# Four-layer convolution network on one core: two reorderings of the matrix engine's work in the deformable loop

## The chip, the cores and the metric

The kernel runs on one core of a Trainium2 chip. The metric is device time in microseconds for one launch. Three executions of the kernel before took 4596.94, 4607.04 and 4609.71 us; the median, 4607.04 us, is the time before.

## The reference, cut to what matters

The reference puts an image batch (8 images, 32 channels, 128 x 128) through four residual layers: a spectral convolution, a graph convolution, a deformable convolution and an averaged-kernel convolution. Only the deformable one is touched. Its core is this:

```python
def dsc_axis(x, offset, weight, axis):       # nine taps k for each pixel, offset along one axis
    ...
    s = grid_sample_zeros(x, ix, iy)         # linear interpolation at pixel + offset[k]
    return jnp.einsum('bchwk,ock->bohw', s, weight)
out_x = dsc_axis(x, offset_x, dscx_w, 'x')
out_y = dsc_axis(x, offset_y, dscy_w, 'y')
```

## The kernel before, in words

`deformable` replaces the gather by matrix products. A sampled line is the sum over all source columns of "how far the sampling point lies past this column, cut to 0..1" (the matrix T) times "what the tap's weight makes of the step from this column to the next" (the matrix Zs). So each of 512 line groups (`ST` = 16 half images x 32; one group is four lines of 128 pixels) needs nine 128 x 512 matrices T, one for each tap, and the products `Zs`, and then sums nine products.

One turn n of the matrix engine's loop (L1695 to L1722) works on two line groups at once: it applies group n and prepares the later ones. Its work has these names:

- a **spread** (`spread`, L1625) is a matmul of 7 or 10 rows by 512 columns that lays a tap's sampling points over the 128 source columns in PSUM. Taps are stored at four partition bases (`GROUPS`, L1323): taps 4, 5, 6 at row group 0 (partitions 0 to 9), taps 7, 8 at row group 1 (from 32), taps 0, 1 at row group 2 (from 64), taps 2, 3 at row group 3 (from 96). Taps 4, 5 and 6 have ten rows, the others seven.
- **ScalarE's spreads** (`fill_scalar`) are two taps into `ps_a`: taps 0 and 2 for i = 0, taps 4 and 7 for i = 1. ScalarE reads them in `rise` (L1534); GpSimd cuts them at 1 (`clip`, L1480).
- **VectorE's spreads** (`fill_vector`) are two taps into `ps_d`: taps 1 and 3 for i = 0, taps 5 and 8 for i = 1. VectorE reads them in `pair` (L1554).
- the **single spread** (`fill_single`) is tap 6 into `ps_s`, read by VectorE in `single` (L1560).
- the **z products** (`make_z`, L1658) are two f32 products of 32 rows by 288 columns into `ps_z`: row groups 0 and 1 for i = 0, row groups 2 and 3 for i = 1. ScalarE copies them to `Zs` in `read_z` (L1540). Each product shows as two matmul records.
- `apply` (L1677) sums taps into `ps_o`, with all 128 rows: taps 1, 3, 0, 2 in the first call (`half`), and taps 6, 5, 8, 4, 7 in the second (`applied`). `apply_first` (L1687) adds the first column's part. VectorE reads `ps_o` in `read_o` (L1568, L1572).

The order of one turn of the matrix engine, written out by hand: first `apply` with `apply_first`; the **first bracket** (the second halves of group n+1: single, scalar, z, vector); in 64 turns `turn(n)` (four transposes, L1671) and in 15 others `make_first` (L1665), both of which write `ps_s` and so wait until VectorE has read the single spread of n+1; second `apply`; the **second bracket** (first halves of group n+2: scalar, z, vector).

Each PSUM buffer is single. `fill_scalar(n, i)` waits for the preceding `rise`, `fill_vector(n, i)` for the preceding `pair`, `make_z(n, i)` for the preceding `read_z` (all one half step back), `fill_single(n)` for `single(n-1)`. ScalarE's own order is rise 0, read_z 0, rise 1, read_z 1. VectorE's is pair 0, single, pair 1, read_o, and in some turns `keep` (L1580) and `stats` (L1591).

Of the kernel before, what the change touches and what calls it, by code (L numbers as in the profile page):

```python
# [1315 lines left out]
def deformable(nc, sems, images, GS, up, off, edge, z0d, wt, uy, u, st):  # L1316
# [8 lines left out]
    with Stage(nc, sems, "df") as s:  # L1325
# [25 lines left out]
        def place(n):  # L1351
            hh, j = divmod(n, LINES)
            return hh // 2, hh % 2, hh, j

        def slot(tap):
            return (SCALAR[0] + VECTOR[0] + SCALAR[1] + VECTOR[1] + (SINGLE,)).index(tap)

        def turn_due(n):

            b, a, hh, j = place(n)  # L1360
            return j % 4 == 0 and (j > 0 and a == 0 or j == 0 and a == 1)

        def turns(n):

            return sum(turn_due(m) for m in range(n + 1))
# [5 lines left out]
        def first_due(n):  # L1371
            return 0 <= n and place(n)[3] == 21 and place(n)[2] + 1 < NH

        with s.block() as block:
# [242 lines left out]
            @block.tensor  # L1617
            def _(pe):
                def spread(n, tap, out):
                    b, a, hh, j = place(n)  # L1620
                    if j % QL == 0:
                        pe.wait_ge(q_in[j // QL], 128 * (hh + 1))
                    g, taps = next((32 * i, t) for i, t in enumerate(GROUPS) if tap in t)
                    r = slice(g, g + 1 + 3 * len(taps))
                    return pe.matmul(out, wt["sel"][r, taps.index(tap), :], ixv[r, :, P * j:P * j + P], start=True, stop=True)  # L1625

                def fill_scalar(n, i):
                    if 2 * n + i:
                        pe.wait_ge(a_read, 2 * n + i)
                    for x, tap in enumerate(SCALAR[i]):  # L1630
                        mm = spread(n, tap, ps_a[:, 512 * x:512 * x + 512])
                    mm.then_inc(a_full, 1)

                def fill_vector(n, i):
                    if 2 * n + i:
                        pe.wait_ge(d_read, 2 * n + i)
                    for x, tap in enumerate(VECTOR[i]):
                        mm = spread(n, tap, ps_d[:, 512 * x:512 * x + 512])
                    mm.then_inc(d_full, 1)

                def fill_single(n):
                    if n:
                        pe.wait_ge(s_read, n)
                    if n >= 2 and turn_due(n - 2):
                        pe.wait_ge(kept, turns(n - 2))
                    if n >= 2 and first_due(n - 2):
                        pe.wait_ge(first_read, place(n - 2)[2] + 2)
                    spread(n, SINGLE, ps_s[:]).then_inc(s_full, 1)

                def make_z(n, i):  # L1650
                    b, a, hh, j = place(n)
                    if j == 0 and i == 0:
                        pe.wait_ge(prep, 11 * (hh + 1))
                    if 2 * n + i:
                        pe.wait_ge(z_read, 2 * n + i)
                    for x in range(2):
                        r = slice(32 * (2 * i + x), 32 * (2 * i + x) + 32)
                        mm = pe.matmul(ps_z[:, x, 0:N9], X[a][r, P * j:P * j + P], WZ[r, a, :], start=True, stop=True)  # L1658
                    mm.then_inc(z_full, 1)

                def make_first(hh):
                    pe.wait_ge(prep, 11 * hh + 2)
                    for q in range(4):
                        r = slice(32 * q, 32 * q + 32)
                        mm = pe.matmul(ps_s[r, 0:N9], X0[r, hh % 2, :], WZ[r, hh % 2, :], start=True, stop=True, tile_position=(32 * q, 32 * q))  # L1665
                    mm.then_inc(first, 1)

                def turn(n):
                    pe.wait_ge(o_read, n)
                    for i in range(4):  # L1670
                        mm = pe.transpose(ps_s[:, P * i:P * i + P], XO[:, (n - 4 + i) % 8], wt["eye"][:])  # L1671
                    mm.then_inc(turned, 1)

                def apply(n, taps, start, stop):
                    for i, k in enumerate(taps):
                        for q in range(4):
                            mm = pe.matmul(ps_o[32 * q:32 * q + 32, 0:P], Zs[:, n % 2, q, 32 * k:32 * k + 32],  # L1677
                                           T[:, n % 2, slot(k), P * q:P * q + P],
                                           start=(start and i == 0), stop=(stop and i == len(taps) - 1))
                    return mm  # L1680

                def apply_first(n):
                    b, a, hh, j = place(n)
                    if j % QL == 0:
                        pe.wait_ge(z0_in[j // QL], 64 * (hh + 1))
                    for q in range(4):
                        pe.matmul(ps_o[32 * q:32 * q + 32, 0:P], Z0[:, P * j + 32 * q:P * j + 32 * q + 32], E[:, P * j:P * j + P],  # L1687
                                  start=False, stop=False)

                make_first(0)  # L1690
                pe.wait_ge(first_read, 1)
                fill_scalar(0, 0)
                fill_vector(0, 0)
                make_z(0, 0)
                for n in range(-1, ST):  # L1695
                    if n >= 0:
                        pe.wait_ge(o_read, n)
                        pe.wait_ge(z_read, 2 * n + 2)
                        pe.wait_ge(d_read, 2 * n + 1)
                        pe.wait_ge(clipped, 2 * n + 1)  # L1700
                        apply(n, VECTOR[0] + SCALAR[0], True, False).then_inc(half, 1)
                        apply_first(n)
                    if n + 1 < ST:
                        fill_single(n + 1)
                        fill_scalar(n + 1, 1)
                        make_z(n + 1, 1)
                        fill_vector(n + 1, 1)
                    if n >= 0:
                        if turn_due(n) or first_due(n):
                            pe.wait_ge(s_read, n + 2)  # L1710
                        if turn_due(n):
                            turn(n)
                        if first_due(n):
                            make_first(place(n)[2] + 1)
                        pe.wait_ge(s_read, n + 1)
                        pe.wait_ge(d_read, 2 * n + 2)
                        pe.wait_ge(clipped, 2 * n + 2)
                        apply(n, (SINGLE,) + VECTOR[1] + SCALAR[1], False, True).then_inc(applied, 1)
                    if n + 2 < ST:
                        fill_scalar(n + 2, 0)  # L1720
                        make_z(n + 2, 0)
                        fill_vector(n + 2, 0)  # L1722


def dft_constants():
# [186 lines left out]
```

## Time and profile before

| what | value |
|---|---|
| time, median of three runs | 4607.04 us (4596.94 to 4609.71) |
| span of the profiled execution, first to last instruction | 4604.2 us |
| TensorE matmul busy, whole span | 3668.1 us (80%) |
| VectorE busy | 2682.9 us (58%) |
| ScalarE busy | 2207.5 us (48%) |
| GpSimd busy | 1498.2 us (33%) |
| deformable loop, first single read to last | 1925.6 to 4129.3 us |

No separate time is listed for the profiled execution itself; its span lies 2.8 us under the median and within the three runs. A timeline row gives the start in us, the duration in us, the engine (PE is a matmul, PEld a weight load), the line, the operation, and in brackets how long the engine had been idle and what ended that. A matmul's duration is modelled, so two rows on PE can overlap. A row with x2 merges two instructions.

### The profile page before, as it was taken

The numbers are of one execution on the slowest core, as the hardware profiler recorded it, in microseconds if no ns is written. First come the engines' busy times: TensorE is split into PE (matmuls) and PEld (weight loads), VectorE is DVE, ScalarE is ACT, GpSimd is POOL, SyncE is SP. The second block draws the span as 40 slices with busy tenths as digits, with TensorE's granted clock in tenths as the row PEclk, the third lists the DMA queues.
The fourth block names the chain that finished last, engine by engine and source line by source line (L and its number), as shares of the span: only waits on it lengthen the run. The fifth ranks groups of instructions, "written<-read, shape, count | busy, mean of one in ns | idle before, by whom it ended". The sixth has DMA issues, their size and how long they took to land. (4 is left out here: it accounts for less than half of the span.)

```text
span 4604.2 us, 149152 instructions
## 1 busy us (share of the span) xinstructions
PE 3668.1 (80%) x61379; PEld 2265.0 (49%) x61379; DVE 2682.9 (58%) x4293; ACT 2207.5 (48%) x2870; POOL 1498.2 (33%) x1462
## 2 busy tenths in 40 slices
PE   7824478236999967299999999999999999990388
PEld 5723445222333322166666666666666666660133
DVE  5305556342333346377778787787878778774311
ACT  5600024221222244177777777777777777762111
POOL 0022200010000023156556565555656556550000
PEclk9956679557999978599999999999999999995699
DMA  3286589997877666212122122212212121119766
GB/s 94 64 175 191 151 180 247 276 287 194 223 220 210 195 232 240 71 45 84 50 72 60 48 70 58 71 53 73 59 43 83 52 74 56 45 46 324 190 187 172
DMA packets 812724, 606.14 MB, mean 132 GB/s; under 512 B 67785, under 2 KB 737097, under 8 KB 803693
## 3 DMA queue, kind: packets, MB, share of 16 engines
q1 hardware_dynamic: 652424, 442.79, 36.3%
q10 hardware_dynamic: 149776, 121.84, 8.7%
q0 software_dynamic: 9984, 33.56, 2.2%
q8 instruction: 430, 7.05, 0.6%
q14 instruction: 110, 0.89, 0.1%
HBM read 383.31 MB, written 214.70 MB: 130 GB/s over the span
## 5 line engine op out<-in xcount | busy, mean ns | idle before, releaser
L1554 DVE TENSOR_SCALAR df_t<-df_d 128x1024 f32<-128x1024 f32 x1024 | 1248.3, 1219 | 258.5 <-PE df_d L1625 255.4
L1534 ACT ACTIVATE df_t<-df_a 128x1024 f32<-128x1024 f32 x1024 | 1049.3, 1025 | 683.7 <-PE df_a L1625 683.7
L1480 POOL TENSOR_SCALAR df_t<-df_t 128x1024 f32<-128x1024 f32 x1024 | 1067.0, 1042 | 922.8 <-ACT df_t L1534 922.8
L1677 PE MATMUL df_o<-df_t,df_zs 128*32 128x128 f32 x36864 | 1220.4, 276 | 0.5 <-DVE df_u L1572 0.5
L1677 PEld LDWEIGHTS df_o<-df_t,df_zs 128*32 128x32 f32 x36864 | 945.2, 110 | 393.6 <-issue 355.6
L1658 PE MATMUL df_z<-df_wz,df_x 32*128 32x288 f32 x4096 | 774.7, 454 | 6.1 <-POOL df_x L1500 5.8
L1540 ACT ACTIVATE df_zs<-df_z 128x576 f32<-128x576 f32 x1024 | 660.7, 645 | 7.3 <-PE df_z L1658 7.3
L1625 PE MATMUL df_a<-df_ix,net_sel 7*128 7x512 bf16 (+1 forms) x2048 | 504.1, 383 | 0.6 <-DVE df_zt L1587 0.6
L1625 PE MATMUL df_d<-df_ix,net_sel 7*128 7x512 bf16 (+1 forms) x2048 | 491.2, 379 | 0.0
L1560 DVE TENSOR_SCALAR df_t<-df_s 128x512 f32<-128x512 f32 x512 | 354.2, 692 | 140.4 <-PE df_s L1625 140.4
L1658 PEld LDWEIGHTS df_z<-df_wz,df_x 32*128 32x128 f32 x4096 | 307.4, 183 | 87.6 <-ACT df_zs L1540 66.7
L1093 POOL CAST of_parts<-of_t_r 128x512 bf16<-128x512 f32 x64 | 64.4, 1006 | 712.6 <-DVE of_t_r L1107 712.6
L976 PE MATMUL dc_c<-dc_x,early_LX 128*64 128x512 f32 x768 | 190.7, 629 | 55.6 <-DVE dc_xt L950 55.6
L1184 PE MATMUL lc_c<-lc_xn,net_L 128*64 128x512 f32 x768 | 190.0, 628 | 56.4 <-DVE lc_x L1161 38.8
L955 DVE BATCH_NORM_STATS2 early_sty<-dc_o 128x512 f32 x64 | 44.4, 694 | 285.4 <-ACT dc_o L993 285.4
L1687 PE MATMUL df_o<-df_e,df_z 128*32 128x128 f32 x4096 | 205.9, 273 | 3.6 <-DMA df_z<-first 3.6
L1625 PE MATMUL df_s<-df_ix,net_sel 10*128 10x512 bf16 x512 | 197.5, 386 | 0.0
L1084 PE MATMUL of_f<-of_hi,early_PW 128*128 128x512 f32 x256 | 140.2, 674 | 54.7 <-DVE of_t_r L1107 36.6
L887 PE MATMUL r_t<-net_eye,r_x 128*128 128x128 f32 x256 | 57.7, 419 | 155.3 <-ACT r_xt L827 79.1
L1154 DVE TENSOR_SCALAR lc_xn<-lc_x,net_GS 128x2048 f32<-128x2048 f32 x32 | 43.1, 1346 | 235.6 <-DMA lc_x<-x 193.5
L976 PE MATMUL dc_c<-dc_x,early_LP 128*64 128x512 f32 x768 | 178.5, 594 | 0.0
L976 PE MATMUL dc_c<-dc_xt,early_LY 128*64 128x512 f32 x768 | 177.8, 592 | 0.0
(224 smaller groups left out, 4222.8 us busy)
## 6 DMA issues: line engine op xcount, KB each, us to landing
r_x<-x SPq DMA_DIRECT2D x64, 512.0 KB, 14.2
x<-r_x ACTq DMA_DIRECT2D x64, 512.0 KB, 11.3
gc_x<-x SPq DMA_DIRECT2D x240, 128.0 KB, 5.1
dc_x<-x SPq DMA_DIRECT2D x240, 128.0 KB, 3.2
dc_xt<-x_2t SPq DMA_DIRECT2D x240, 128.0 KB, 4.6
lc_x<-x SPq DMA_DIRECT2D x112, 256.0 KB, 4.6
fw_x<-in_x SPq DMA_DIRECT2D x32, 512.0 KB, 6.7
iv_x<-in_x SPq DMA_DIRECT2D x64, 256.0 KB, 4.7
```

The lines of the kernel that those rows point to most:

```text
L976: mm = pe.matmul(bank[64 * t:64 * t + 64, :], wt[w_][:, d, :], t_[:, k, t:R2:2, d:d + W], start=(d == 0), stop=(d == 2))
L1084: pe.matmul(ps_f[n % NB][:], wt["PW"][:, m, :], HI[:, b % 2, m, 512 * c:512 * c + 512], start=(m == 0), stop=False)
L1184: mm = pe.matmul(bank[64 * t:64 * t + 64, :], w, line, start=(d == 0), stop=(d == 3))
L1480: g.tensor_scalar(t, t, 1.0, 0.0, ALU.min, ALU.max).then_inc(clipped, 1)
L1534: act.activation(t, ps_a[:], ACT.Relu).then_inc(a_read, 1)
L1540: act.activation(Zs[:, n % 2, 2 * i:2 * i + 2, :], ps_z[:, :, 0:N9], ACT.Copy).then_inc(z_read, 1)
L1554: v.tensor_scalar(t, ps_d[:], 0.0, 1.0, ALU.max, ALU.min).then_inc(d_read, 1)
L1560: v.tensor_scalar(T[:, n % 2, 8], ps_s[:], 0.0, 1.0, ALU.max, ALU.min).then_inc(s_read, 1)
L1625: return pe.matmul(out, wt["sel"][r, taps.index(tap), :], ixv[r, :, P * j:P * j + P], start=True, stop=True)
L1658: mm = pe.matmul(ps_z[:, x, 0:N9], X[a][r, P * j:P * j + P], WZ[r, a, :], start=True, stop=True)
L1677: mm = pe.matmul(ps_o[32 * q:32 * q + 32, 0:P], Zs[:, n % 2, q, 32 * k:32 * k + 32], T[:, n % 2, slot(k), P * q:P * q + P], start=(start a ...
L1687: pe.matmul(ps_o[32 * q:32 * q + 32, 0:P], Z0[:, P * j + 32 * q:P * j + 32 * q + 32], E[:, P * j:P * j + P], start=False, stop=False)
```

## The change

Two pairs of calls in the matrix engine's loop trade places. In the first bracket ScalarE's spreads (taps 4 and 7) are issued ahead of the single spread (tap 6). In the second bracket VectorE's spreads (taps 1 and 3), with their wait for the preceding `pair`, are issued ahead of the z products. No instruction is added or removed, and the orders of the other engines stay.

```diff
@@ -1701,8 +1701,8 @@
                     if n + 1 < ST:
+                        fill_scalar(n + 1, 1)
                         fill_single(n + 1)
-                        fill_scalar(n + 1, 1)
                         make_z(n + 1, 1)
                         fill_vector(n + 1, 1)
@@ -1718,8 +1718,8 @@
                     if n + 2 < ST:
                         fill_scalar(n + 2, 0)
+                        fill_vector(n + 2, 0)
                         make_z(n + 2, 0)
-                        fill_vector(n + 2, 0)
```

## Rows read from the trace of the kernel before

**Rows 1.** Busy table of a stretch: PE, PEld, DVE, ACT, POOL, PE clock, DMA, GB/s

```profile
2900.00:3100.00 200.00, 198.23 (x4583) 132.59 (x4581) 159.72 (x201) 146.87 (x188) 120.06 (x118) 1.00 0.24 68
```

**Rows 2.** Query of line 1560: count, duration (min, median, max), first and last start

```profile
L1560 DVE TENSOR_SCALAR df_t<-df_s x512: 680/692/694, 1925.6 to 4129.3; 128x512 f32<-128x512 f32 x171
```

**Rows 3.** Waits from 1929 to 4134 us: total us, times, longest us

```profile
DVE df_t L1554 <- PE df_d L1625: 253.2, 385, 0.9
...
PEld df_z L1658 <- ACT df_zs L1540: 65.2, 336, 0.2
...
PEld df_s L1671 <- DVE df_t L1560: 54.1, 64, 0.8
```

**Rows 4.** Groups by line and form, 1929 to 4134 us: busy us, mean ns, idle before

```profile
L1591 DVE BATCH_NORM_STATS2 net_stf<-df_u 128x6 f32<-128x512 f32 x62 | 42.4, 684 | 0.0
L1671 PE MATMUL df_s<-net_eye,df_xo 128*128 128x128 f32 x256 | 42.0, 286 | 22.6 <-DVE df_t L1560 22.6
...
L1665 PE MATMUL df_s<-df_wz,df_first 32*32 32x288 f32 x120 | 10.3, 413 | 4.8 <-DVE df_t L1560 4.8
```

**Rows 5.** Timeline of one ordinary turn, first bracket to next first bracket

```profile
2600.84 0.39 PE L1625 MATMUL df_s<-df_ix,net_sel 10*128 10x512 bf16 x1
...
2600.84 0.38 PE L1625 MATMUL df_a<-df_ix,net_sel 7*128 7x512 bf16 x1
2600.85 0.51 PE L1658 MATMUL df_z<-df_wz,df_x 32*128 32x288 f32 x2
...
2601.07 0.37 PE L1625 MATMUL df_a<-df_ix,net_sel 10*128 10x512 bf16 x1
...
2601.26 0.69 DVE L1560 TENSOR_SCALAR df_t<-df_s 128x512 f32<-128x512 f32 x1 [0.27 <-PE df_s L1625]
2601.28 0.37 PE L1625 MATMUL df_d<-df_ix,net_sel 10*128 10x512 bf16 x1
2601.48 1.02 ACT L1534 ACTIVATE df_t<-df_a 128x1024 f32<-128x1024 f32 x1 [0.79 <-PE df_a L1625]
2601.58 1.03 PEld L1677 LDWEIGHTS df_o<-df_t,df_zs 128*32 128x32 f32 x40 [0.42 <-issue]
...
2601.87 1.22 DVE L1554 TENSOR_SCALAR df_t<-df_d 128x1024 f32<-128x1024 f32 x1
2602.41 0.65 ACT L1540 ACTIVATE df_zs<-df_z 128x576 f32<-128x576 f32 x1
...
2602.81 0.10 PEld L1625 LDWEIGHTS df_a<-df_ix,net_sel 7*128 7x128 bf16 x2 [0.20 <-issue]
...
2603.00 0.28 DVE L1568 COPY df_xo<-df_o 128x128 f32<-128x128 f32 x1
2603.10 0.19 PEld L1658 LDWEIGHTS df_z<-df_wz,df_x 32*128 32x128 f32 x2 [0.19 <-ACT df_zs L1540]
...
2603.14 0.09 PEld L1625 LDWEIGHTS df_d<-df_ix,net_sel 7*128 7x128 bf16 x2
...
2603.45 0.41 PE L1658 MATMUL df_z<-df_wz,df_x 32*128 32x288 f32 x2
2603.78 0.81 PEld L1677 LDWEIGHTS df_o<-df_t,df_zs 128*32 128x32 f32 x32 [0.39 <-issue]
...
2603.95 1.22 DVE L1554 TENSOR_SCALAR df_t<-df_d 128x1024 f32<-128x1024 f32 x1 [0.67 <-PE df_d L1625]
...
2605.01 0.09 PEld L1625 LDWEIGHTS df_s<-df_ix,net_sel 10*128 10x128 bf16 x1 [0.20 <-issue]
```

**Rows 6.** Timeline of a turn with transposes, and of the one behind it

```profile
2504.75 0.42 PEld L1671 LDWEIGHTS df_s<-net_eye,df_xo 128*128 128x128 f32 x4 [0.84 <-DVE df_t L1560]
...
2506.57 0.19 PEld L1658 LDWEIGHTS df_z<-df_wz,df_x 32*128 32x128 f32 x2
...
2507.26 0.81 PEld L1677 LDWEIGHTS df_o<-df_t,df_zs 128*32 128x32 f32 x32 [0.39 <-DVE df_xo L1568]
...
2509.37 0.09 PEld L1625 LDWEIGHTS df_d<-df_ix,net_sel 10*128 10x128 bf16 x2 [0.45 <-DVE df_t L1554]
```

## The prediction, made before the changed kernel was run

> **What bounds the kernel now.** I read the page first, for where the time is: the deformable loop runs from 1925.6 to 4129.3 us, 512 turns and so 4.31 us for each [rows 2], nearly half of the kernel, and the change touches nothing else. The busy table of a stretch inside it shows TensorE's granted clock at 1.00, its upper level of 2.4 GHz, and PE busy for 198 of 200 us [rows 1]. That looks like a loop that TensorE alone sets, but modelled matmul ends overlap the next ones, so I went on to the waits. There the weight load of the z products waits in 336 turns for ScalarE's `read_z` [rows 3]. These waits are short, 0.19 us, but a wait on the engine that everything hangs on counts in full. The timeline of one ordinary turn then shows how the loop closes [rows 5]. I count from the first weight load of the first bracket, 2600.84 us (the matmul stands at the same time to 0.01), and call that t = 0. The next first bracket begins at 2605.01, so the turn takes 4.17 to 4.18 us.
>
> The reader is to see this chain in it [rows 5]. Tap 4's spread starts at 0.23, because tap 6's spread holds row group 0 from 0 to then. It ends at 0.60, `rise` begins at 0.64, `read_z` begins at 1.57, ends at 2.22 (0.65 long), and the z products of the second bracket begin at 2.26, while the bracket's first spreads had begun at 1.97. From the z products to the first `apply` it is 0.68 (3.10 to 3.78), and from there to the next first bracket 1.23 (3.78 to 5.01). Sum: 2.26 + 0.68 + 1.23 = 4.17, the whole turn. So in an ordinary turn the loop is ScalarE's chain and not TensorE's work alone. With no wait the bracket would take 0.69, as it does in the turn with transposes (6.57 to 7.26) [rows 6], and not 0.97 (2.81 to 3.78) [rows 5]: the wait costs 0.28 us.
>
> VectorE's chain is almost as long, and this is what decides here. Tap 6's spread ends at 0.39, `single` begins at 0.42, `pair` 1 at 1.03, ends at 2.25 (1.22 long), and VectorE's spreads of the second bracket have their weights loaded at 2.30, a mere 0.04 behind the z products [rows 5]. Two chains are thus tied, one from tap 4 by ScalarE to the z products, one from tap 6 by VectorE to VectorE's spreads.
>
> Special turns: 256 transposes at four each are 64 turns, and 120 products of `make_first` at eight records each are 15 [rows 4]. In these the second `apply` is held until `single` has been read (64 waits, 54.1 us, on L1560 [rows 3]); by the second bracket `read_z` is long over, and the z products wait for nothing [rows 6]. Ordinary are 512 - 64 - 15 = 433 turns.
>
> **First bracket: tap 4 and tap 6 trade places on row group 0.** The three spreads on that row group (taps 6, 4, 5) start 0.00, 0.23 and 0.44 us into the bracket, one behind another, while tap 7 on row group 1 and the z products on groups 2 and 3 start at 0.00 and 0.01 [rows 5]. The bracket's length for TensorE (0.74 to the next `apply`, 1.58 - 0.84) hangs on these three in a row, whose number and length don't change: 0. Tap 4's spread comes earlier by 0.21 to 0.23, so `rise` 1 and `read_z` 1 do. Their start was set by that spread, with ScalarE idle 0.79 before it [rows 5]. `read_z` is then over and seen at 2.26 - 0.21 = 2.05. Tap 6's spread comes later by the same: it starts at 0.22 and ends at 0.59, so `single` begins at 0.63, `pair` 1 at 1.24 and ends at 2.46. No slack on VectorE takes that up, since it was idle 0.27 ahead of `single` and runs on without a gap from there into `pair` 1.
>
> **Second bracket: VectorE's spreads ahead of the z products.** The wait for `pair` 1 moves ahead of the z products. What is queued behind the waiting instruction on TensorE is the z products and then the first `apply`, the first bracket and so the whole next turn; `read_z` 0 on ScalarE waits for the z products, VectorE's next `pair` for the spreads. A `pair` that ended at 2.25 was followed by the weight load at 2.30, so one ending at 2.46 is followed at 2.51. In the trace a spread does wait like this on `pair` in another place (0.45 us before it) [rows 6]. The z products come right behind, on other row groups, at 2.52. Before it was 2.26: **0.26 us later**. From there 0.68 and 1.23 as before, for a turn of 2.52 + 0.68 + 1.23 = 4.43. The 0.47 us from 2.05, when `read_z` has released the z products, to 2.52 is now an idle for nothing.
>
> What the second edit gives: VectorE's spreads are reported complete without the z products ahead of them. Before, the next `pair` 0 began at 3.95, when the second z records had ended (3.45 + 0.41 = 3.86), though the spreads started at 3.14 and last some 0.39 [rows 5]. So completions are handed on in program order. That is most of the 253 us that VectorE idles ahead of `pair` [rows 3]. Afterwards `pair` 0 can begin at 2.51 + 0.39 + 0.04 = 2.94 and is over at 4.16, ahead of the next first bracket at 4.43. But it was over in time before, too: at 3.11 + 1.22 = 4.33, whereas the spreads that wait for it began on row group 0 at 4.18 + 0.44 = 4.62. The gain falls where nobody waits: 0. Its cover in a turn with `stats`, 0.68 more on VectorE [rows 4]: `read_o` from about 2.38, `stats` from 2.59, `pair` 0 from 3.3 to 4.55, seen by 4.60, against tap 8's spread at 4.43 + 0.22 = 4.65. Still 0, by a thin margin; if it is gone, 0.1 us in some 60 turns, 6 us.
>
> In the Trainium skill, "TensorE: Matmul & The Clock Gate" (Part 3, what overlaps and what doesn't) says that matmuls start and end in strict program order and that only weight loads are pulled ahead. For the ends the trace agrees (the `pair` at 3.95); for the starts it does not, since tap 7, behind tap 4 in the program, started 0.23 ahead of it on a row group of its own. By the rule the z products stay behind the held spreads, as in my sum; by the row alone one could think that they pass them, which is the first rival.
>
> **Special turns.** There the second `apply` waits for the transposes, and these for `single`, which comes 0.21 later: 0.21 in each of 79 turns. Their second bracket waits for nothing, then as now (the second bracket begins 1.82 behind the transposes, 4.75 to 6.57 [rows 6], and these at 0.63 + 0.69 + 0.05 = 1.37, so at 3.19; `pair` 1 has been seen by 2.51).
>
> **The sum.** 433 x 0.26 = 112.6; 79 x 0.21 = 16.6; together +129 us. The span becomes 4604.2 + 129 = 4733, and from the median of the runs, which lies 2.8 us above the span, 4607 + 129 = 4736 us, 2.8% slower. The bounds: the shift of `single` is 0.19 (tap 6's start to tap 5's is 0.44, halved 0.22, less rounding of two rows) to 0.23 (tap 6 to tap 4); the z products stand 0.04 (the distance of the two loads now) to 0.09 (a spread's weight load, if it must end first) behind that. So 0.23 to 0.32 for an ordinary turn and 0.19 to 0.23 for a special one: +115 to +157 us, 4722 to 4764. I take 0.26, as the two loads of different row groups stand 0.01 apart elsewhere [rows 5].
>
> **The rivals.** (1) *Faster: the z products pass the held spreads.* If the order in the queue does not hold them, as it did not hold tap 7 behind tap 4 [rows 5], they begin at 2.05. The first `apply` then needs row groups 2 and 3 free: the spreads start at 2.51, and in the first bracket `apply` came 0.30 behind the last spread (1.28 to 1.58), so 2.81 in place of 2.94. An ordinary turn gains 0.13: -56 + 17 = -40 us, 4567. It decides from the point where z starts under 2.26. Against it: tap 4 was held by a busy row group, which is not a semaphore; a wait stands in the queue itself, and everything behind it would have to pass it. (2) *The single read is not late.* If tap 6 didn't pay for its second place, VectorE's chain stays and only the tie of 0.04 to 0.05 is lost: 433 x 0.05 = +22 us, 4629. Against it is the 0.23 that tap 4 pays in that place now. (3) *No difference.* TensorE's 198 of 200 us [rows 1] would be real work; then no order within a bracket matters, and the time stays 4607. Against it is the sum above, which closes without a remainder, and the turn with transposes, whose second bracket is 0.28 shorter. (4) *Slower still*: the thin margin on VectorE goes and `pair` 0 becomes late in many turns, 0.1 x 433 = 43 us more, 4779.
>
> **How the numbers follow.** A change under 0.3% (14 us) can't be told from none by a measurement of this kernel. Chances: my forecast 0.80, rival 1 0.07, rival 2 0.05, rival 3 0.03, rival 4 0.05. Faster is rival 1, 0.07; same is rival 3, 0.03; slower the rest, 0.90. The predicted time is 4736. The range takes the forecast's bounds, 4722 to 4764, and lets out the scatter of the runs (4597 to 4610) on either side: 4708 to 4772. That leaves the rivals outside, 0.20.
>
> **What would show it.** Right: an ordinary turn of 4.43 us; `single` 0.63 behind the bracket's start and `rise` at 0.42; no wait of a z weight load on ScalarE in an ordinary turn, but one of VectorE's spreads (a weight load of `df_d`) on L1554 in some 430 turns, at 0.54 us in each (1.97 to 2.51), less the 0.2 that the profile leaves as issue; VectorE's idle ahead of `pair` 0 shorter. Turns with transposes longer by 0.2. Wrong, if z loads stand ahead of the `df_d` loads in the second bracket (rival 1), if `single` still starts at 0.42 (rival 2), or if the first bracket's own length changes from 0.74, since I take it that the order on a row group costs nothing.

## The result and the profile after

The changed kernel takes 4741.64 us (median of 4, 4738.23 to 4745.14) against 4603.19 us for the kernel before in the same comparison (4596.94 to 4609.71). The ratio is 1.0298, 95% interval 1.0281 to 1.0315: slower by 3.0%. The prediction was 4736, in a range of 4708 to 4772.

The page of the changed kernel begins so: the same number of instructions, a longer span.

```profile
span 4736.5 us, 149152 instructions
```

The span grew by 132.3 us. The query of line 1560, which answers to [rows 2], gives the loop; from the first to the last single read it is 2331.5 us in place of 2203.7, so 127.8 us of the growth are in the loop.

```profile
L1560 DVE TENSOR_SCALAR df_t<-df_s x512: 679/692/694, 1928.5 to 4260.0; 128x512 f32<-128x512 f32 x171
```

The waits of the loop in the changed kernel answer to [rows 3] (engine, line, releaser, total us, times, longest us):

```profile
DVE df_t L1560 <- PE df_s L1625: 420.7, 498, 6.8
...
PEld df_d L1625 <- DVE df_t L1554: 189.9, 438, 1.7
DVE df_t L1554 <- PE df_d L1625: 111.5, 385, 0.7
PEld df_s L1671 <- DVE df_t L1560: 68.0, 64, 1.1
```

The reader is to see three things. The wait of the z weight load on ScalarE (336 times before) is gone. In its place VectorE's spreads wait for `pair`, 438 times, 0.43 us each. And VectorE waits 111.5 us ahead of `pair` where it waited 253.2: the second edit did free it, and the turn gained nothing by that. The idle time moved to the place ahead of `single`, where the query of line 1560 has 420.7 us in place of 140.4.

The timeline of an ordinary turn of the changed kernel answers to [rows 5]:

```profile
2604.21 0.09 PEld L1625 LDWEIGHTS df_a<-df_ix,net_sel 10*128 10x128 bf16 x2 [0.20 <-issue]
...
2604.44 0.37 PE L1625 MATMUL df_s<-df_ix,net_sel 10*128 10x512 bf16 x1
...
2604.65 1.02 ACT L1534 ACTIVATE df_t<-df_a 128x1024 f32<-128x1024 f32 x1 [0.83 <-PE df_a L1625]
...
2604.86 0.69 DVE L1560 TENSOR_SCALAR df_t<-df_s 128x512 f32<-128x512 f32 x1 [0.90 <-PE df_s L1625]
2604.96 1.03 PEld L1677 LDWEIGHTS df_o<-df_t,df_zs 128*32 128x32 f32 x40 [0.42 <-issue]
...
2605.46 1.22 DVE L1554 TENSOR_SCALAR df_t<-df_d 128x1024 f32<-128x1024 f32 x1
2605.57 0.65 ACT L1540 ACTIVATE df_zs<-df_z 128x576 f32<-128x576 f32 x1
...
2606.19 0.10 PEld L1625 LDWEIGHTS df_a<-df_ix,net_sel 7*128 7x128 bf16 x2 [0.20 <-issue]
...
2606.73 0.09 PEld L1625 LDWEIGHTS df_d<-df_ix,net_sel 7*128 7x128 bf16 x2 [0.45 <-DVE df_t L1554]
...
2606.74 0.30 PEld L1658 LDWEIGHTS df_z<-df_wz,df_x 32*128 32x128 f32 x4
...
2607.16 1.23 DVE L1554 TENSOR_SCALAR df_t<-df_d 128x1024 f32<-128x1024 f32 x1 [0.29 <-PE df_d L1625]
2607.42 0.81 PEld L1677 LDWEIGHTS df_o<-df_t,df_zs 128*32 128x32 f32 x32 [0.39 <-issue]
...
2608.65 0.09 PEld L1625 LDWEIGHTS df_a<-df_ix,net_sel 10*128 10x128 bf16 x2 [0.20 <-issue]
```

Counted from the bracket's start at 2604.21: `rise` 0.44, tap 6's spread 0.23, `single` 0.65, `pair` 1 at 1.25 and over at 2.47, its successor's weights at 2.52, the z products at 2.53, the first `apply` at 3.21, the next turn at 4.44. `read_z` was over at 2606.22, that is 2.01, and the z products stood still for another 0.52 us behind a wait that wasn't theirs.

A turn with transposes in the changed kernel:

```profile
2594.65 0.09 PEld L1625 LDWEIGHTS df_a<-df_ix,net_sel 10*128 10x128 bf16 x2 [0.20 <-issue]
...
2596.03 0.42 PEld L1671 LDWEIGHTS df_s<-net_eye,df_xo 128*128 128x128 f32 x4 [1.06 <-DVE df_t L1560]
...
2599.78 0.09 PEld L1625 LDWEIGHTS df_a<-df_ix,net_sel 10*128 10x128 bf16 x2 [0.20 <-issue]
```

The transposes stand 1.38 us behind the bracket's start, and the turn takes 5.13 us. Before, the turn of [rows 6] had its bracket start at 2503.58 and its transposes at 2504.75, 1.17 later, and took 4.90 (the other turns with transposes 4.91).

### The profile page after: what moved, and what is told of

Read it like the earlier page. It is cut to its first block and busy times, and to the rows that moved or that the text cites. A ratio compares the mean times of both kernels' runs of the same rounds, so it can differ in the third digit from the quotient of the medians.

```text
span 4736.5 us, 149152 instructions
## 1 busy us (share of the span) xinstructions
PE 3722.5 (79%) x61379; PEld 2266.3 (48%) x61379; DVE 2676.7 (57%) x4293; ACT 2208.5 (47%) x2870; POOL 1498.9 (32%) x1462
## 5 line engine op out<-in xcount | busy, mean ns | idle before, releaser
L1560 DVE TENSOR_SCALAR df_t<-df_s 128x512 f32<-128x512 f32 x512 | 354.2, 692 | 421.1 <-PE df_s L1625 420.7
L1625 PE MATMUL df_a<-df_ix,net_sel 7*128 7x512 bf16 (+1 forms) x2048 | 398.3, 386 | 0.6 <-DVE df_zt L1587 0.6
L1625 PEld LDWEIGHTS df_d<-df_ix,net_sel 7*128 7x128 bf16 (+1 forms) x2048 | 135.9, 91 | 190.5 <-DVE df_t L1554 189.9
L1625 PEld LDWEIGHTS df_a<-df_ix,net_sel 7*128 7x128 bf16 (+1 forms) x2048 | 96.3, 91 | 205.0 <-issue 202.9
```

The costliest lines, as they stand in the source:

```text
L1560: v.tensor_scalar(T[:, n % 2, 8], ps_s[:], 0.0, 1.0, ALU.max, ALU.min).then_inc(s_read, 1)
```

## The experiments

Each kernel was timed against the kernel before, and its ratio is to those runs of the kernel before. Turn lengths are read between the first weight loads of neighbouring first brackets; where one length is given for a kind of turn, it is that of most turns of the kind. The diffs are cut to the calls that move.

**First edit alone.** Only the first bracket is changed:

```diff
+                        fill_scalar(n + 1, 1)
                         fill_single(n + 1)
-                        fill_scalar(n + 1, 1)
```

> First bracket's edit alone (ScalarE's spreads ahead of the single one), second bracket as before. Theory (two chains, each through one engine): read_z 1 is seen at 2.05 us into the turn and the z products start then; VectorE's spreads still start at 2.51, and the first apply 0.30 behind them, at 2.81 in place of 2.94. Ordinary turn 4.04 us in place of 4.18, special turns 0.22 longer: 433 x -0.14 + 79 x 0.22 = -43 us, ratio 0.991. Rival A (the later single read costs wherever it stands, the order in the second bracket does not matter): the whole loss of 130 us is here, ratio 1.028. Rival B (the loss is all in the second edit and the first one is hidden): ratio 1.000.

Measured: 4574.76 us against 4609.96, ratio 0.9922 (0.9896 to 0.9948). It is *faster* than the kernel before, by 0.8%, with an interval clear of 1. Its timeline, an ordinary turn:

```profile
2603.61 0.09 PEld L1625 LDWEIGHTS df_a<-df_ix,net_sel 10*128 10x128 bf16 x2 [0.20 <-issue]
...
2605.66 0.30 PEld L1658 LDWEIGHTS df_z<-df_wz,df_x 32*128 32x128 f32 x4
...
2606.13 0.09 PEld L1625 LDWEIGHTS df_d<-df_ix,net_sel 7*128 7x128 bf16 x2 [0.17 <-DVE df_t L1554]
...
2606.45 0.81 PEld L1677 LDWEIGHTS df_o<-df_t,df_zs 128*32 128x32 f32 x32 [0.23 <-DVE df_xo L1568]
...
2607.68 0.10 PEld L1625 LDWEIGHTS df_a<-df_ix,net_sel 10*128 10x128 bf16 x2 [0.20 <-issue]
```

The z products start at 2.05, as expected, VectorE's spreads at 2.52, the same as in the changed kernel, and the first `apply` 0.32 behind these, at 2.84; the turn is 4.07. So the late `single` is in this kernel too, and even sets the turn (2.52 + 0.32 + 1.23 = 4.07), but it costs far less: only the first `apply` stands behind VectorE's spreads, and the z products are already running. The expected 0.30 from the spreads to `apply` was 0.32. Sum: 433 x -0.11 + 79 x 0.22 = -30 us. Both rivals fall.

**Second edit alone.** Only the second bracket is changed:

```diff
                         fill_scalar(n + 2, 0)
+                        fill_vector(n + 2, 0)
                         make_z(n + 2, 0)
-                        fill_vector(n + 2, 0)
```

> Second bracket's edit alone (VectorE's spreads ahead of the z products), first bracket as before. Theory: the spreads are released at 2.30 us into the turn, 0.04 behind the z products before, so the z products start at 2.31 in place of 2.26: ordinary turn 4.22 to 4.23, special turns unchanged, 433 x 0.05 = +20 us, ratio 1.0045. Rival A (later single read alone to blame): 1.000 or a gain from VectorE's earlier pair. Rival B (the second edit alone holds the z products by a whole step): +130 us, ratio 1.028.

Measured: 4632.58 us against 4609.96, ratio 1.0039 (1.0020 to 1.0057). An ordinary turn:

```profile
2600.19 0.09 PEld L1625 LDWEIGHTS df_s<-df_ix,net_sel 10*128 10x128 bf16 x1 [0.20 <-issue]
...
2602.49 0.10 PEld L1625 LDWEIGHTS df_d<-df_ix,net_sel 7*128 7x128 bf16 x2 [0.23 <-DVE df_t L1554]
...
2602.49 0.30 PEld L1658 LDWEIGHTS df_z<-df_wz,df_x 32*128 32x128 f32 x4
...
2603.18 0.81 PEld L1677 LDWEIGHTS df_o<-df_t,df_zs 128*32 128x32 f32 x32 [0.39 <-issue]
...
2604.41 0.09 PEld L1625 LDWEIGHTS df_s<-df_ix,net_sel 10*128 10x128 bf16 x1 [0.20 <-issue]
```

Spreads and z products at 2.30, a turn of 4.22. The two edits are -0.8% and +0.4% alone and +3.0% together: the loss belongs to neither, but to the first one's late `single` reaching the z products through the second one's order.

**The changed kernel with VectorE's `pair` 1 ahead of `single`.** This takes the single read out of the chain and leaves TensorE's order as changed (`held` is true in the 79 special turns):

```diff
                         pair(n + 1, 0)
-                        single(n + 1)
-                        pair(n + 1, 1)
+                        if held(n):
+                            single(n + 1)
+                            pair(n + 1, 1)
+                        else:
+                            pair(n + 1, 1)
+                            single(n + 1)
```

> The changed kernel with VectorE reading pair 1 ahead of the single spread, but for the 79 turns with transposes or make_first. Theory: pair 1 then starts as soon as its spreads are complete (0.85 us into the turn), is seen at 2.12, and the z products start at 2.13 in place of 2.53: ordinary turn 4.04 in place of 4.44, but VectorE's turns with stats get 0.2 longer. Against the kernel before: 433 x -0.14 + 62 x 0.19 + 79 x 0.23 = -31 us, ratio 0.993. Rival (not VectorE's chain by the single spread, but the array's work in the new orders makes the turn long): stays at 1.028.

Measured: 4634.34 us against 4609.96, ratio 1.0048 (1.0034 to 1.0062). That is 2.4% under the changed kernel (1.0048 / 1.0298 = 0.976), so the array's work in the new orders is not the cause; but 0.993 was expected, and the turn is 4.17, not 4.04. Both `apply` and VectorE's output read are seen in this ordinary turn:

```profile
2608.89 0.09 PEld L1633 LDWEIGHTS df_a<-df_ix,net_sel 10*128 10x128 bf16 x2 [0.20 <-issue]
...
2611.04 0.30 PEld L1666 LDWEIGHTS df_z<-df_wz,df_x 32*128 32x128 f32 x4
...
2611.50 0.28 DVE L1572 COPY df_xo<-df_o 128x128 f32<-128x128 f32 x1
...
2611.83 0.81 PEld L1685 LDWEIGHTS df_o<-df_t,df_zs 128*32 128x32 f32 x32 [0.49 <-DVE df_xo L1572]
```

The z products come 2.15 into the turn, near the 2.13 expected, and `apply` could follow 0.68 later, at 2611.72. It comes at 2611.83, 0.05 after the end of `read_o`: `apply` writes `ps_o` and waits for `read_o`, which now stands behind the single read. My expectation had left that wait out. It had also left out the turns behind the special ones, which take 4.27.

**Both chains short.** The first edit alone, left out in the 79 special turns, the second bracket as before, and VectorE's order as in the last diff:

```diff
+                        if held(n):
+                            fill_single(n + 1)
                         fill_scalar(n + 1, 1)
+                        if not held(n):
+                            fill_single(n + 1)
```

> First bracket's edit alone, but in the 79 turns with transposes or make_first the single spread stays ahead; second bracket as before; VectorE reads pair 1 ahead of the single spread in the other turns. Theory: z products start at 2.05, VectorE's spreads at 2.12, the first apply 0.68 behind the z products at 2.73: ordinary turn 3.96, turns with stats bound by VectorE's own 4.1 to 4.2, special turns as before: 433 x -0.22 + 62 x 0.2 = -83 us, ratio 0.982. Rival (the loop is TensorE's work and cannot go under 4.18 or so by order): 1.000.

Measured: 4614.39 us against 4609.96, ratio 1.0021 (1.0003 to 1.0039). Missed by 2%, for the same reason, and more plainly:

```profile
2602.53 0.68 DVE L1564 TENSOR_SCALAR df_t<-df_s 128x512 f32<-128x512 f32 x1
2602.58 0.19 PEld L1666 LDWEIGHTS df_z<-df_wz,df_x 32*128 32x128 f32 x2
...
2603.13 0.28 DVE L1572 COPY df_xo<-df_o 128x128 f32<-128x128 f32 x1
...
2603.47 0.81 PEld L1685 LDWEIGHTS df_o<-df_t,df_zs 128*32 128x32 f32 x32 [0.59 <-DVE df_xo L1572]
```

The z products are 2.05 behind the bracket's start (2600.53), as expected, and `apply` could follow at 2603.26. It waits for `read_o`, which ends at 2603.41. The gain of both chains turned into a new wait: 0.21 us in each ordinary turn. The turns behind the special ones take 4.28. Taken by itself the run fits the rival as well (a floor of 4.17 in the array's work), which the next one decides.

**Output read ahead of the single read.** As before, with one more move on VectorE:

```diff
                         if held(n):
                             single(n + 1)
-                            pair(n + 1, 1)
-                        else:
-                            pair(n + 1, 1)
-                            single(n + 1)
+                        pair(n + 1, 1)
                     if n >= 0:
                         read_o(n)
+                    if n + 1 < ST and not held(n):
+                        single(n + 1)
```

> As e4_both_chains_short, but VectorE reads the output (read_o) between pair 1 and the single spread. Theory for the miss of e4: the first apply waits for read_o, which stood behind the single read there and ended at 2.9 us into the turn; here it ends at 2.41 and releases in time, so the first apply follows 0.68 behind the z products at 2.73 and an ordinary turn takes 3.96 in place of 4.18. Turns with stats get about 0.4 longer, since VectorE then has the single read, stats and pair 0 in a row. 433 x -0.22 + 62 x 0.42 = -69 us, ratio 0.985. Rival (the array's work, not a wait, keeps the turn at 4.17): ratio 1.00 as e4.

Measured: 4533.65 us against 4612.83, ratio 0.9836 (0.9816 to 0.9855). Ordinary turns take 3.97, as this one with the z products 2.05 and `apply` 2.74 behind its start:

```profile
2621.84 0.09 PEld L1633 LDWEIGHTS df_a<-df_ix,net_sel 10*128 10x128 bf16 x2 [0.20 <-issue]
...
2623.89 0.30 PEld L1666 LDWEIGHTS df_z<-df_wz,df_x 32*128 32x128 f32 x4
...
2624.58 0.81 PEld L1685 LDWEIGHTS df_o<-df_t,df_zs 128*32 128x32 f32 x32 [0.39 <-DVE df_u L1576]
...
2625.81 0.09 PEld L1633 LDWEIGHTS df_a<-df_ix,net_sel 10*128 10x128 bf16 x2 [0.20 <-issue]
```

The rival falls. But `stats` now lengthens the turn behind it: most of those take about 4.35, some 4.12 or 4.29. In the rows of one of them `stats` runs ahead of `pair` 0, `pair` 0 ends late, at 2715.80, and VectorE's next spreads wait for it:

```profile
2713.99 0.68 DVE L1595 BATCH_NORM_STATS2 net_stf<-df_u 128x6 f32<-128x512 f32 x1
...
2714.59 1.21 DVE L1558 TENSOR_SCALAR df_t<-df_d 128x1024 f32<-128x1024 f32 x1
...
2714.97 0.09 PEld L1633 LDWEIGHTS df_a<-df_ix,net_sel 10*128 10x128 bf16 x2 [0.20 <-issue]
...
2715.85 0.09 PEld L1633 LDWEIGHTS df_d<-df_ix,net_sel 10*128 10x128 bf16 x2 [0.46 <-DVE df_t L1558]
...
2719.32 0.09 PEld L1633 LDWEIGHTS df_a<-df_ix,net_sel 10*128 10x128 bf16 x2 [0.20 <-issue]
```

**First edit alone, not in special turns.** The kernel before with the conditional order of "both chains short" in the first bracket and nothing else:

```diff
+                        if held(n):
+                            fill_single(n + 1)
                         fill_scalar(n + 1, 1)
+                        if not held(n):
+                            fill_single(n + 1)
```

> The first bracket's edit alone, left out in the 79 turns with transposes or make_first. Theory: the ordinary turn is 4.07 as in e1_first_only, and the special ones stay as before: 433 x -0.11 = -48 us, ratio 0.990, 17 us under e1. Rival (the special turns' loss in e1 comes from elsewhere, as from their second bracket): no better than e1, ratio 0.992 to 0.994.

Measured: 4565.31 us against 4612.83, ratio 0.9903 (0.9883 to 0.9923). By the times alone it isn't clear of the first edit everywhere (0.9922), as the intervals overlap; by the turns it is: ordinary ones 4.07 in both, turns with transposes 4.91 here and 5.12 there.

**The changed kernel's TensorE order with VectorE's new order.** On the changed kernel:

```diff
                         pair(n + 1, 0)
-                        single(n + 1)
+                        if held(n):
+                            single(n + 1)
                         pair(n + 1, 1)
                     if n >= 0:
                         read_o(n)
+                    if n + 1 < ST and not held(n):
+                        single(n + 1)
```

> The changed kernel's order on TensorE in every turn; on VectorE pair 1, then read_o, then the single read, but for the 79 special turns. Theory (VectorE's chain through the single read makes the changed kernel slow): VectorE's spreads are released at 2.12 and the z products behind them at 2.13, the first apply at 2.81: ordinary turn 4.04 in place of 4.44; turns with stats some 0.3 longer than that, special turns 0.23 longer than before. Against the kernel before 433 x -0.14 + 62 x 0.3 + 79 x 0.23 = -24 us, ratio 0.995, so 155 us under the changed kernel. Rival (the z products behind the spreads cost by themselves): near 1.03, or 1.005 as e3.

Measured: 4598.96 us against 4612.83, ratio 0.9979 (0.9964 to 0.9993), so 3.1% under the changed kernel (0.9979 / 1.0298 = 0.969) with TensorE's order untouched. An ordinary turn is 4.06 long in place of 4.44:

```profile
2613.37 0.09 PEld L1633 LDWEIGHTS df_a<-df_ix,net_sel 10*128 10x128 bf16 x2 [0.20 <-issue]
...
2614.23 1.23 DVE L1558 TENSOR_SCALAR df_t<-df_d 128x1024 f32<-128x1024 f32 x1 [0.89 <-PE df_d L1633]
...
2615.52 0.30 PEld L1666 LDWEIGHTS df_z<-df_wz,df_x 32*128 32x128 f32 x4
...
2616.20 0.81 PEld L1685 LDWEIGHTS df_o<-df_t,df_zs 128*32 128x32 f32 x32 [0.39 <-DVE df_xo L1572]
...
2617.43 0.10 PEld L1633 LDWEIGHTS df_a<-df_ix,net_sel 10*128 10x128 bf16 x2 [0.20 <-issue]
```

`pair` 1 starts 0.86 into the turn in place of 1.25, and the z products 2.15 in place of 2.53. Most turns behind one with `stats` take 4.35, those with transposes 5.13. The expected 0.995 was somewhat too good: the ordinary turn is 4.06 and not 4.04, some 9 us in all, and the turns behind the special ones take 4.17, which I hadn't counted. An ordinary turn here is 0.09 longer than with the second bracket as before (3.97), which is what the second edit costs once VectorE is early.

**`stats` moved into VectorE's gap.** To see whether a version beats all of them, `stats` of a turn goes between `pair` 0 and `pair` 1 of the next (`count_due` is the loop over `stats`, which stood behind `read_o`):

```diff
                         pair(n + 1, 0)
+                        count_due(n - 1)
```

> As e5_pair_then_out, but VectorE does the stats of a turn in the next turn, between pair 0 and pair 1, where it idled 0.74 us. Theory: the turns with stats fall from 4.35 to 3.97, since 0.68 fits in that gap: about 62 x -0.38 = -23 us against e5, ratio to the kernel before 0.979. Rival (those turns are long for another reason, as the finishing work on GpSimd): as e5, 0.984.

Measured: 4516.08 us against 4608.64, ratio 0.9807 (0.9786 to 0.9829), 1.9% under the kernel before. The interval overlaps that of the order without this move (0.9816 to 0.9855), so the times alone do not set the two apart. The loop does: from the first single read to the last it is 2110.4 us (1924.7 to 4035.1) in place of 2132.4 (1936.9 to 4069.3), 22 us less where 23 were expected, and no turn behind one with `stats` is over 4.06. The rows show a turn with `stats` of 3.97 us, with the 0.68 inside it:

```profile
2688.50 0.09 PEld L1636 LDWEIGHTS df_a<-df_ix,net_sel 10*128 10x128 bf16 x2 [0.20 <-issue]
...
2688.65 0.68 DVE L1595 BATCH_NORM_STATS2 net_stf<-df_u 128x6 f32<-128x512 f32 x1
...
2689.47 1.22 DVE L1558 TENSOR_SCALAR df_t<-df_d 128x1024 f32<-128x1024 f32 x1
...
2692.47 0.09 PEld L1636 LDWEIGHTS df_a<-df_ix,net_sel 10*128 10x128 bf16 x2 [0.20 <-issue]
```

## Why the prediction was right

**Two tied chains bound the loop.** Shown. The first edit alone made ScalarE's chain shorter and VectorE's longer, and the turn still fell from 4.18 to 4.07, since there only `apply` stands behind VectorE's spreads. The second alone put the z products behind VectorE's chain and lost the tie of 0.04 (4.22). Taking both chains down, with the output read out of the way, brought 3.97. TensorE at 198 of 200 us busy was not a bound: rival 3 falls.

**First bracket.** `single` 0.63 forecast, 0.65 found; `rise` 0.42 and 0.44; the bracket's length for TensorE 0.74 and 0.75. The order on the row group costs the array 0.01 us at most. Rival 2, an unshifted `single`, falls.

**Second bracket.** The z products were forecast at 2.52 and came at 2.53, 0.01 behind the spreads and 0.52 after `read_z` had ended. That answers rival 1: what is queued behind a wait on TensorE stays there, though its own row groups are free and its data is ready. The wait of VectorE's spreads showed as 0.43 us, where 0.54 less 0.2 was forecast; only the 0.10 of the weight load ahead of it comes off.

**The gain of the second edit, counted at nothing.** VectorE's `pair` 0 did start early (2.95 into the turn, 2.94 forecast), and the idle time ahead of `pair` fell by 142 us with no effect on the turn. The prediction says that nobody had waited for `pair` 0 before, and reads this from tap 5's spread at 4.62. It overlooks tap 8's, on a row group of its own:

```profile
2605.23 0.11 PEld L1625 LDWEIGHTS df_d<-df_ix,net_sel 7*128 7x128 bf16 x2
```

These weights came 0.22 into the next bracket, 0.06 after `pair` 0 had ended (3.95 + 1.22 in [rows 5], so 2605.17), and in the changed kernel 0.03 into it. So tap 8 very likely did wait, but the bracket's length, 0.74 before and 0.75 after, hangs on the three spreads of row group 0, and the gain stays 0. In turns with `stats` the margin was less thin than forecast: in the turn that starts at 3350.80 `pair` 0 runs from 3.18 to 4.39, not from 3.3 to 4.55. Those turns took 4.44 like the others, so rival 4 did not come.

**The sum.** 433 x 0.26 = 113 us stood. The special turn grew by 0.22 where 0.21 was forecast (4.91 to 5.13): 79 x 0.01, under 1 us. Seven turns follow one with both transposes and `stats`, and there VectorE already made the turn long, 4.36 before and 4.53 after, so that 0.17 and not 0.26 was added. Sum 112.6 + 17.4 - 0.6 = 129 us, against 127.8 in the loop. The span grew by 132.3; the other 4.5 us lie outside the loop. The medians differ by 138 us, 9 more than forecast, and the single runs of one kernel by 7 to 13 us.

The larger misses were in the expectations of two experiments, the changed kernel with `pair` 1 ahead and "both chains short". They left out a wait (`o_read`) that has over 0.4 us to spare in the kernel before (`read_o` ends at 3.28, `apply` begins at 3.78 [rows 5]), and that became the bound once VectorE was reordered.

## What to carry to other kernels

An engine's queue ties chains together: a wait placed ahead of ready work delays that work by the whole lateness of another engine, so put the instruction whose wait ends last at the end of its bracket. Two edits can each be harmless or even good and cost 3% together; price them as one cycle, from the releasing instruction round to itself, and list every wait on that cycle with its spare time before moving anything, since the one with the least spare time is the next bound. Moving work into an idle slot that the timeline shows (here 0.74 us for 0.68 of `stats`) gave close to what was forecast: 22 us in the loop for 23.

## What the runs showed of the hardware

In these traces matmuls of different row groups start out of program order when an earlier one's row group is busy (tap 7 0.23 us ahead of tap 4 in [rows 5]), but not when an earlier one waits for a semaphore: there the z products, on free row groups, started 0.01 us after the spreads that were released at last. Completions reach the other engines in program order in both cases: `pair` 0 began 0.81 us after its spreads' weights were loaded with the z products ahead of them (3.14 to 3.95 in [rows 5]), and 0.43 us after with the z products behind them (2606.73 to 2607.16). ScalarE's `rise` shows it in the first bracket: the completion that it awaits is tap 7's, over at 2601.22, but it begins at 2601.48, 0.04 after tap 4, the earlier one in the program, is over (2601.07 + 0.37) [rows 5]. The Trainium skill, "TensorE: Matmul & The Clock Gate" (Part 3), has both starts and ends in program order; for the ends these runs agree, for the starts the measurement decides otherwise.
